# The first expert stage: from all experts on all tokens to tokens sorted by expert

**Trace summary.** The page is one execution under the profiler, slowest core; times in us unless marked ns, Lnnn a source line. Parts: engine busy times, 40 slices in busy tenths (PEclk is TensorE's granted clock), DMA queues, the critical chain, the costliest instruction groups (busy, mean ns, idle before and its releaser), DMA issues.

```text
span 2039.9 us, 28501 instructions
## 1 busy us (share of the span) xinstructions
PE 1832.4 (90%) x9162; PEld 878.1 (43%) x9162; DVE 1641.1 (80%) x1431; ACT 1348.5 (66%) x1496; POOL 204.7 (10%) x154
## 2 busy tenths in 40 slices
PE   1532979999999999999999999999998989998998
PEld 1521434444444444444446444444453334455443
DVE  7655679888989898989568687877858988855998
ACT  6876158787887887887245566555546877635776
POOL 0000002000001011001440000000006910000000
PEclk7555999999999999999996999999989999988999
DMA  9996056655455555454400311111003079912321
GB/s 388 410 421 239 32 176 209 196 160 166 150 151 171 153 151 184 140 155 160 175 0 1 106 52 42 52 40 42 0 22 124 0 313 428 426 68 62 138 103 73
DMA packets 94757, 309.87 MB, mean 152 GB/s; under 512 B 15561, under 2 KB 52905, under 8 KB 80959
## 3 DMA queue, kind: packets, MB, share of 16 engines
q1 hardware_dynamic: 94674, 308.79, 42.7%
HBM read 295.78 MB, written 12.98 MB: 151 GB/s over the span
## 4 chain that ended last, share of the span: by engine, by line
PE 51%; DVE 4%; ACT 2%; issue 2%; POOL 1%; ACTq 0%; DVEq 0%; POOLq 0%
PE psum L1154 13%; PE psum L1166 13%; PE psum L1244 8%; PE psum L1102 8%; PE psum L1127 1%; PE psum L1129 1%; PE psum L1222 1%; DVE prod L1796 1%; PE psum L1141 1%; POOL halves L583 1%; PE psum L927 1%; PE psum L935 1%; PE psum L922 1%; DVE fW L1330 1%; PE psum L1132 1%
## 5 line engine op out<-in xcount | busy, mean ns | idle before, releaser
L739 ACT ACTIVATE ss<-KR,cls 128x1024 bf16<-128x1024 int16 x384 | 412.9, 1138 | 102.9 <-DVE pl L1616 102.1
L1102 PE MATMUL psum<-ph,Tt 128*128 128x512 bf16 x1536 | 416.4, 380 | 11.7 <-DVE pl L1616 11.7
L826 ACT ACTIVATE hid<-psum,fB 128x1024 f32<-128x1024 f32 x208 | 227.3, 1112 | 201.1 <-PE psum L1154 199.4
L1154 PE MATMUL psum<-hTp,fW 128*128 128x512 bf16 (+1 forms) x1248 | 294.1, 387 | 8.8 <-ACT hid L826 7.7
L1166 PE MATMUL psum<-hidp,fW 128*128 128x512 bf16 x1248 | 280.0, 379 | 4.2 <-ACT mk L842 2.2
L1613 DVE TENSOR_TENSOR ph<-ss,Ahi 128x3072 bf16<-128x3072 bf16 x128 | 228.3, 1783 | 54.4 <-PE psum L1102 50.2
L1739 DVE TENSOR_TENSOR hidp<-hid,hidp 128x1024 bf16<-128x1024 f32 x208 | 245.6, 1222 | 20.9 <-ACT hidp L820 16.0
L1102 PEld LDWEIGHTS psum<-ph,Tt 128*128 128x128 bf16 x1536 | 150.0, 98 | 195.4 <-issue 9.9
L1102 PE MATMUL psum<-pl,Tt 128*128 128x512 bf16 x768 | 228.9, 380 | 0.0
L1616 DVE TENSOR_TENSOR pl<-ss,Alo 128x3072 bf16<-128x3072 bf16 x128 | 227.8, 1780 | 0.0
L1154 PEld LDWEIGHTS psum<-hTp,fW 128*128 128x128 bf16 x1248 | 117.7, 99 | 173.5 <-ACT hid L826 38.1
(11 more groups left out here) (237 smaller groups left out, 2075.2 us busy)
## 6 DMA issues: line engine op xcount, KB each, us to landing
Ar<-in_adjT SPq DMA_DIRECT2D x64, 1024.0 KB, 11.6
Ab<-in_adjT SPq DMA_DIRECT2D x128, 512.0 KB, 3.9
A<-in_adjT SPq DMA_DIRECT2D x32, 2048.0 KB, 10.8
mB<-mk_d SPq DMA_DIRECT2D x64, 512.0 KB, 3.7
Tt<-T_d SPq DMA_DIRECT2D x128, 192.0 KB, 2.3
Tt<-Tn_d SPq DMA_DIRECT2D x128, 64.0 KB, 2.0
T_d<-tb SPq DMA_DIRECT2D x32, 192.0 KB, 1.9
RD<-rden_d SPq DMA_DIRECT2D x12, 512.0 KB, 5.0
```

The lines of the kernel that those rows point to most:

```text
L739: last = nc.scalar.activation(ss[s % 2][:, h, :], KR[:, h, rb * RB:(rb + 1) * RB], ACT.Sigmoid, scale=STEP, bias=cls[:, ds(t * HEADS + h, 1)])
L826: nc.scalar.activation(hid[j % HB][:, :], flat[:, j % 2 * CW:j % 2 * CW + CW], func, bias=fB1[:, j:j + 1]).then_inc(act_done[k], 1)
L1102: last = nc.tensor.matmul(psum[:, 2 * h + q, :], Tt[s % AS][:, h, w, :], mv[:, q * CH:(q + 1) * CH], start=fresh and k == 0, stop=False, s ...
L1154: last = nc.tensor.matmul(psum[:, j % 2 * 2 + b, :], fW[0][x][:, j * P:(j + 1) * P], hTp[y][:, ds(q * CW + b * CH, CH)], start=(w == 0), s ...
```

**Timings so far.**

| | before |
|---|---|
| time, median of 3 runs | 2040.38 us (2039.81 to 2041.03) |
| span of the profiled execution | 2039.9 us |
| time of the profiled execution | taken as its span, 2039.9 us, which lies among the three times |
| TensorE matmul busy, whole span | 1832.4 us (90%) |
| VectorE, ScalarE, GpSimd busy | 1641.1, 1348.5, 204.7 us |
| TensorE busy and clock, 1160 to 1260 us (expert stage) | 100.00 us, granted clock 1.00 |
| VectorE, ScalarE busy there | 79.16, 57.99 us |
| TensorE busy and clock, 1120 to 1140 us | 14.50 of 20 us, 0.91 |
| TensorE busy and clock, 1520 to 1540 us | 15.61 of 20 us, 0.67 |

**Task.**

```python
B, S, D, F, E, K = (8, 1024, 128, 512, 8, 2)
gelu = lambda t: jax.nn.gelu(t, approximate=False)
shared = gelu(x @ W1s + b1s) @ W2s + b2s
rw = jax.nn.softmax(x @ Wr, axis=-1)
topw, topi = jax.lax.top_k(rw, K)
topw = topw / jnp.sum(topw, axis=-1, keepdims=True)
mask = jnp.sum(jax.nn.one_hot(topi, E, dtype=topw.dtype) * topw[..., None], axis=-2)
h = gelu(jnp.einsum('bsd,edf->bsef', x, W1p) + b1p)
priv = jnp.einsum('bsef,efd->bsed', h, W2p) + b2p
routed = jnp.einsum('bsed,bse->bsd', priv, mask)
return shared + routed
...
x = x + _L0_ffn_ref(_layernorm(x, axis=-1)[None], ...)[0]
```

**Modification.** The shared expert still runs on all tokens. For the other eight, the slot of each (token, choice) pair is worked out from a running count: pairs are sorted by expert, and each expert's part is filled up to whole tiles of 256 slots, 39 tiles in all. GpSimd stores the token rows (512 bytes, the high and the low part) into `xs_d` by 64 indirect DMAs of 128 rows. Each tile loads its 256 rows and the weights of its expert from DRAM; the rows are transposed, go through up, gelu, split and down, and the results are stored to `y_d` in slot order. After the last store GpSimd fetches the two results of each token by 64 indirect DMAs into `zr`; they are weighted, added, transposed back and added to `xT`. The share broadcasts `mB` are gone from this stage; the second expert stage stays as it is. The diff, cut to its core:

```diff
@@ sizes
+NF0 = 4
+F0 = NF0 * P
+SL = 256
+NTL = 2 * N // SL + NE - 1
+NCK = NTL * SL // P
+NU = NW * NF0
+U0, A0, D0, L0, Y0 = NU, NU + 2, NW, NU + 4, NW
+RS = 3
+YS = 4
+K_IO, K_US, K_END = 0, 128, 256
@@ sync engine
+            def sparse_loads():
+                sp.dma_start(xs_d.rearrange("(a p) c -> p a c", p=P),
+                             zero[:, 0:2 * P].unsqueeze(1).to_broadcast([P, NCK, 2 * P])).then_inc(s_in.s, 16)
...
+                for i, dst in enumerate((w1_d, w2_d)):
+                    for l in range(2):
+                        sp.dma_start(dst[:, :, l * F0:(l + 1) * F0].rearrange("e p c -> p e c"),
+                                     fW[i][l][:, F0:(NE + 1) * F0].rearrange("p (e c) -> p e c", e=NE)
+                                     ).then_inc(s_in.s, 16)
...
+                sp.wait_ge(placed.s, placed.n + 3)
+                sp.wait_ge(moved, 2 * NT * 16)
+                with sp.Fori(0, NTL // RS) as i:
+                    for s in range(RS):
+                        n = RS * i + s
+                        e = sp.value_load(tile_e[0:1, ds(n, 1)], min_val=0, max_val=NE - 1)
+                        sp.wait_ge(x_turned.s, x_turned.n + n + 1)
+                        sp.dma_start(xrow[s][:, :, :],
+                                     xs_d[ds(n * SL, SL), :].rearrange("(h p) c -> p h c", p=P)
+                                     ).then_inc(xr_in[s].s, 16)
+                        sp.wait_ge(act_done[0], A0 + n + 1)
+                        sp.dma_start(w1t[s][:, :, :].rearrange("p l c -> p (l c)"),
+                                     w1_d[ds(e, 1), :, :].rearrange("o p c -> p (o c)")).then_inc(w1_in[s].s, 16)
+                        sp.dma_start(b1t[s][:, :], a["B1r_0"][ds(e, 1), :, :].rearrange("o p c -> p (o c)")
+                                     ).then_inc(w1_in[s].s, 16)
+                        sp.wait_ge(down_done[0], D0 + n + 1)
+                        sp.dma_start(w2t[s][:, :, :].rearrange("p l c -> p (l c)"),
+                                     w2_d[ds(e, 1), :, :].rearrange("o p c -> p (o c)")).then_inc(w2_in[s].s, 16)
+
@@ gpsimd engine
+            pool.wait_ge(s_in.s, s_in.n + 112)
+            pool.wait_ge(placed.s, placed.n + 2)
+            for t in range(NT):
+                pool.wait_ge(rows_ok.s, rows_ok.n + t // 4 + 1)
+                for k in range(2):
+                    pool.indirect_dma_start(
+                        xs_d, bass.IndirectOffsetOnAxis(ap=posi[:, k * NT + t:k * NT + t + 1], axis=0),
+                        hrow[:, t, :, :].rearrange("p l f -> p (l f)"), None).then_inc(moved, 16)
+            for s in range(YS):
+                pool.wait_ge(y_out[s].s, y_out[s].n + 16 * ((NTL - 1 - s) // YS + 1))
+            for t in range(NT):
+                for k in range(2):
+                    pool.indirect_dma_start(
+                        zr[:, k, t, :], None, y_d,
+                        bass.IndirectOffsetOnAxis(ap=posi[:, k * NT + t:k * NT + t + 1], axis=0)
+                    ).then_inc(z_in[t // 8], 16)
 
@@ scalar engine
+                def column(n):
+                    act.wait_ge(x_turned.s, x_turned.n + RS + n + 1)
+                    if n >= 2:
+                        act.wait_ge(up_done[0], U0 + 2 * (n - 1))
+                    nc.scalar.activation(xcol[n % 2][:, :, :].rearrange("p l c -> p (l c)"),
+                                         psumb[:, n % 2, 0:2 * SL], ACT.Copy).then_inc(x_ok.s, 1)
+
+                def tile_hidden(n):
+                    if n >= RS:
+                        act.wait_ge(hid_lo[0], L0 + 2 * (n - RS) + 2)
+                    act.wait_ge(w1_in[n % RS].s, w1_in[n % RS].n + 32 * (n // RS) + 32)
+                    for f in range(NF0):
+                        if f % 2 == 0:
+                            act.wait_ge(up_done[0], U0 + 2 * n + f // 2 + 1)
+                        at = (2 + n % 2 * 2) * CH + f * SL
+                        last = nc.scalar.activation(hidt[n % RS][:, f, :], flat[:, at:at + SL], ACT.Gelu,
+                                                    bias=b1t[n % RS][:, f:f + 1])
+                    last.then_inc(act_done[0], 1)
+
+                def stored(n):
+                    act.wait_ge(y_used[0], Y0 + n + 1)
+                    act.dma_start(y_d[n * SL:(n + 1) * SL, :].rearrange("(h p) c -> p h c", p=P),
+                                  yrow[n % YS][:, :, :]).then_inc(y_out[n % YS].s, 16)
+
+                act.wait_ge(act_done[0], A0)
+                act.sem_inc(act_done[0], RS)
+                column(0)
+                for n in range(NTL):
+                    if n + 1 < NTL:
+                        column(n + 1)
+                    tile_hidden(n)
+                    if n >= 3:
+                        stored(n - 3)
+                for n in range(NTL - 3, NTL):
+                    stored(n)
+                for t in range(NT):
+                    act.wait_ge(z_in[t // 8], 256)
+                    nc.scalar.activation(zr[:, 0, t, :], zr[:, 0, t, :], ACT.Copy,
+                                         scale=rs[:, 6, t:t + 1]).then_inc(z_one.s, 1)
@@ tensor engine
+            def sparse_tensor():
+                logits(0)
+                pe.wait_ge(f_lo, NC + 2)
+
+                def up(j):
+                    q, f = j // NF0, j % NF0
...
+                def shares_turned(b):
+                    pe.wait_ge(r_mk8, b)
+                    for t in range(8 * b, 8 * b + 8):
+                        at = 6 * CH + t % 8 * P
+                        last = nc.tensor.transpose(flat[0:NE, at:at + P], s1[:, t, :], ident)
+                    last.then_inc(r_tr, 1)
+
+                pe.wait_ge(r_sel, 1)
...
+                def turned(n):
+                    pe.wait_ge(xr_in[n % RS].s, xr_in[n % RS].n + 16 * (n // RS) + 16)
+                    if n >= 2:
+                        pe.wait_ge(x_ok.s, x_ok.n + n - 1)
+                    for l in range(2):
+                        for h in range(2):
+                            at = l * SL + h * P
+                            last = nc.tensor.transpose(psumb[:, n % 2, at:at + P],
+                                                       xrow[n % RS][:, h, l * P:(l + 1) * P], identb[:, :])
+                    last.then_inc(x_turned.s, 1)
+
+                def tile_up(n):
+                    pe.wait_ge(w1_in[n % RS].s, w1_in[n % RS].n + 32 * (n // RS) + 32)
+                    pe.wait_ge(x_ok.s, x_ok.n + n + 1)
+                    if n >= 2:
+                        pe.wait_ge(act_done[0], A0 + RS + n - 1)
+                    for f in range(NF0):
+                        at = (2 + n % 2 * 2) * CH + f * SL
+                        for w, (x, y) in enumerate(parts):
+                            last = nc.tensor.matmul(flat[:, at:at + SL], w1t[n % RS][:, x, f * P:(f + 1) * P],
+                                                    xcol[n % 2][:, y, :], start=(w == 0), stop=(w == 2),
+                                                    skip_group_check=True)
+                        if f % 2:
+                            last.then_inc(up_done[0], 1)
+
+                def tile_down(n):
+                    pe.wait_ge(w2_in[n % RS].s, w2_in[n % RS].n + 16 * (n // RS) + 16)
+                    pe.wait_ge(hid_lo[0], L0 + 2 * n + 2)
+                    if n >= 2:
+                        pe.wait_ge(y_used[0], Y0 + n - 1)
+                    for h in range(2):
+                        at = h * SL
+                        for f in range(NF0):
+                            for l in ((0, 1), (1, 0))[f == NF0 - 1]:
+                                if l == 0:
+                                    last = nc.tensor.matmul(
+                                        psum[:, 6 + n % 2, at:at + SL].rearrange("p (l c) -> p l c", l=2),
+                                        hidb[n % RS][:, 0, f, h * P:(h + 1) * P], w2t[n % RS][:, :, f * P:(f + 1) * P],
+                                        start=(f == 0), stop=(f == NF0 - 1), skip_group_check=True)
+                                else:
+                                    nc.tensor.matmul(psum[:, 6 + n % 2, at:at + P],
+                                                     hidb[n % RS][:, 1, f, h * P:(h + 1) * P],
+                                                     w2t[n % RS][:, 0, f * P:(f + 1) * P],
+                                                     start=False, stop=False, skip_group_check=True)
+                    last.then_inc(down_done[0], 1)
+
+                pe.sem_inc(x_turned.s, RS)
+                pe.sem_inc(down_done[0], RS)
+                turned(0)
+                for n in range(NTL):
+                    if n + 1 < NTL:
+                        turned(n + 1)
+                    tile_up(n)
+                    if n >= 2:
+                        tile_down(n - 2)
+                tile_down(NTL - 2)
+                tile_down(NTL - 1)
+
+                pe.wait_ge(y_used[0], Y0 + NTL)
+                for c in range(NC):
```

(205 more changed lines are left out.)

269 lines of the change are left out of this document (198 added, 71 removed).

**After the run.** Slower: a run takes 6.3% more time than it did.

The kernel after the change takes 2171.12 us (2163.55 to 2173.82, 4 runs) against 2040.43 us before (4 runs): a ratio of 1.0631, 95% interval 1.0611 to 1.0651. The profiled execution is the shortest of the four, with a span of 2161.7 us.

The account below looks back on a forecast made before the run. It took no engine as full, but serial stores, row-load gaps and gathers as the bound: 25 + 77 + 7 + 254 + 8 + 77 + 6 = 454 us against 396, about 58 more; with a little for the clock, 2105 us, range 2015 to 2215.

Parts of the forecast that it names:

- the order in which SyncE issues each tile's loads: Sorted tiles: row load issued behind the previous tile's w2 load leaves TensorE idle about 3.3 us per tile.
- The term that was mis-sized: Sorted tiles: at most 3.2 us matmuls and transposes plus about 3.3 us gap, 6.5 us each, 254 us for 39.
- up to 3 us more: Sorted tiles: added cost per tile if TensorE's clock falls to its lower level in gaps; only a little allowed.
- The indirect transfers: GpSimd, before and after the tiles: 64 stores and 64 gathers at 1.2 us each, 77 us each, run serially.
- The smaller terms: Around stores, tiles and gathers: 25 us until slots known, 7 landing and fill, 8 drain, 6 tail.
- The strongest way to the other side: Sorted tiles: row loads hidden, about 2.8 us each, 109 us in all, kernel about 1950 us; chance of faster 0.20.

**Why the prediction was right on the side and short on the size.**

**The main cause of the loss is the order in which SyncE issues each tile's loads, and it was named ahead.** SyncE issued the load of a tile's rows behind the load of another tile's second weights (w2), which waits for the down matmuls of an earlier tile, and TensorE's next work, the transposes, needs those rows. In the trace TensorE waits 135.6 us for rows in 38 tiles, 3.57 us each. With nothing changed but that the row loads are issued two tiles earlier the kernel took 2046.84 us in place of 2171.12; with the loads of the first weights (w1) and the bias moved ahead as well it took 2009.30 us, 1.75% below the kernel before, at the same bytes and with all 128 indirect transfers in place.

**The direction was right, the size was half.** The forecast was 2105 us, 65 more; measured were 131 more, inside the wide range of 2015 to 2215 us.

**The term that was mis-sized is the tile.** It was put at 3.2 us of matmuls and 3.3 us of gap in which TensorE has no work, 6.5 in all and 254 us for 39. The gap came out nearly so (3.57 us), but the tiles took 303.6 us, 7.8 each, as the work of TensorE took (303.6 - 135.6) / 39 = 4.3 us, 1.1 us more per tile and 43 us in all. The reason is the clock: after gaps of 3.6 us the granted clock of the tiles was 0.73 to 0.84, a mix of the two levels, 1.2 and 2.4 GHz. Twelve up matmuls took 2.77 us in one tile and 1.47 us in another. With zeros multiplied in the gaps the clock was 1.00 in most of the tiles, and from the first row load to the last down matmul they took 260.3 in place of 305.8 us, the kernel 2119.00 us. The prediction saw this possibility, "up to 3 us more" per tile, and allowed too little for it: its parts add up to 58 us more than before, so that 7 of its 65 us were left for the clock.

**The indirect transfers came out near their place, with luck.** They were put at 1.2 us each, 77 us for the 64 stores and 77 us for the 64 fetches, by a guess between an issue of 0.43 us and a landing of 2.0 us, with no row of an indirect transfer behind it; the stores came 1.35 us apart (86.6 us for 64) and the fetches 1.25 us (79.7 us). With plain loads in place of the fetches, which leave out the sorting back, the kernel took 2118.40 us, so the fetches are worth about 53 us. The stores leave TensorE nearly without work for 45 us (0.48 us busy from 1180 to 1225 us), as the forecast had it; no run took them out, so what they are worth in the kernel's time is not shown.

By the Trainium skill, page "Perfetto Trace Analysis", section "DMA Instruction — SWDGE (GPSIMD)", the profile ends the record of a DMA that GpSimd issues when its last descriptor is generated and not when the data has moved. The trace agrees: the last fetch's record ends at 1614.19 us, and ScalarE's use of its data starts at 1615.78 us.

An estimate by the Trainium skill, page "DMA: Bandwidth & Descriptors", section "Anatomy of one DMA — SWDGE (gpsimd) path", is 2.0 us fixed plus 64 KB at 436 GB/s, 2.15 us per fetch; the trace's median from issue to landing is 2.5 us, and the measurement decides. The fetches overlap, so the price of 64 in a row is their pitch of 1.25 us.

**The smaller terms.** The slots were known after 24.5 us (25 forecast); it took 4.8 us from the last store to the first tile's transposes and 3.5 us from the last down matmul to the first fetch (7 and 8 forecast); the tail took 10.4 us (6 forecast), with the matmuls that turn the last rows back at a granted clock of 0.50 behind their wait for the fetches.

**The strongest way to the other side was over-rated.** It said that with the row loads hidden tiles would run at 2.8 us and the kernel at 1950 us. When they were hidden, TensorE waited for the bias load instead, and a tile took 4.9 us; with that load ahead too, 4.0 us, and the kernel came to 2009.30 us. In that last kernel SyncE waited 0.9 us for other engines from 1235 to 1375 us of the trace, against 184.7 us from 1235 to 1525 us in the kernel after the change: its own four issues and two reads of the expert number per tile had become the pace, mostly 3.5 to 4.0 us from one w2 load to the next. The 2.8 us had no term for that work. This is read from the trace; no run took work off SyncE.

**What to carry to other kernels.**

When one engine issues all loads of a tile in order, look for a wait that stands ahead of a load which the waited-for engine needs next: here such a load paid issue and landing in each tile although each had three buffers. Leaving out work did not pay here as long as the tiles ran as a ring of waits, in which TensorE was busy 54% of the time and VectorE, ScalarE and the DMA engines less; with the loads moved ahead of the wait it did. Count the issuing engine's own instructions too, as they can be the next limit. And the short gaps cost twice here, once as idle time and once through the clock of the matmuls behind them.

**What the runs showed of the hardware that had not been expected.**

- Gaps of 3.6 us between some 4 us of matmuls held TensorE's granted clock at 0.73 to 0.84; 28 useless matmuls of 256 columns per gap brought it to 1.00 and made the kernel 52 us faster.
- GpSimd's indirect stores took 0.95 to 1.67 us to issue up to about 1173 us, while the shared expert ran on the other engines, and an even 0.95 us or so after that, each with 0.30 us between them. No run tried why.
- From the start of the issue of the w2 load to that of the next row load SyncE spent 1383.34 - 1381.82 = 1.5 us, most of it on reading the expert number and on its own instructions: two fifths of the gap of 3.7 us in that tile. With the row, w1 and bias loads ahead of the wait, four issues and two such reads took SyncE mostly 3.5 to 4.0 us per tile, in which it waited for another engine once, for 0.9 us, in 140 us.
